# Attention spread over the scan's steps, with V stationary in column tiles and identity streams ahead of each S transposed

### Which function is being tuned?

```python
def decoder(x, ctx):
    h = layernorm(x)
    q, k, v = bitlinear(h, w_q), bitlinear(h, w_k), bitlinear(h, w_v)      # 16 heads of 32
    s = where(causal, q @ k.T / sqrt(32), -1e30)
    x = x + bitlinear(softmax(s) @ v, w_o)
    u = silu(conv(in_proj(ctx)));  dt_lo, B, C = x_proj(u)
    delta = softplus(dt_proj(dt_lo));  A = -exp(A_log)                     # 16 states a channel
    for t in range(512):
        state = state * exp(delta[t] * A) + delta[t] * u[t] * B[t]
        y[t] = state @ C[t]
    x = x + (y + D * u) * silu(layernorm(x).T)
    return x + experts(layernorm(x))                                       # 8 experts, top 2
```

### What does the change do?

- The projections, the maxima and their transposition of turn t+1 are done during turn t, and for turn 0 ahead of the loop. They share one bank (`ps_x`) in a row, two or three tiles of scores at a time (`FILLS`).
- The scores transposed are made for two heads at once, in two banks. Each multiply uses only the 32 rows of its head, from q and k unmasked; the copies of q masked to one head are gone, and so is their mask.
- Ahead of each such pair TensorE multiplies 512 columns of `xqT` by the identity into each of the two banks; the scores then overwrite them.
- In the product with V, V (33 columns) is stationary and the probabilities stream. Two heads stand in two column tiles of one bank. The result is transposed, so ScalarE copies it to SBUF and TensorE transposes it back.
- The eight pairs stand at the steps of `S_STEP` and `PV_STEP`. The state's accumulation runs on into the next turn's first three steps.
- C has 4 buffers in place of 8, and VectorE's half of the products with B moves to other steps.

```diff
-MAX_STEP = [[m for m in range(16) if 1 + m // 3 == n] for n in range(NST)]
-AT_STEP = [[i for i in range(16) if 8 + i // 2 == n] for n in range(NST)]
-QZ_STEP = {3: [0], 4: [1], 10: [2], 12: [3]}
-DVE_DBU = [1, 3, 5, 7, 9, 11, 13, 15]
+FILLS = [(hh, qts) for hh in range(HG) for qts in ((0, 2), (1,), (3,))]
+FILL_STEP = {5: [0], 6: [1, 2], 7: [3], 8: [4], 10: [5, 6], 11: [7, 8], 12: [9], 13: [10], 14: [11]}
+S_STEP = {1: 0, 2: 1, 4: 2, 6: 3, 8: 4, 9: 5, 11: 6, 13: 7}
+PV_STEP = {2: 0, 3: 1, 5: 2, 7: 3, 9: 4, 10: 5, 12: 6, 14: 7}
+DVE_DBU = [3, 4, 5, 9, 10, 11, 12, 13]
...
                     def scores_t(j):
+                        kt, w = j % TB, S - j % TB * P
...
+                        pe.wait_ge(exp_done, it * 16 + 2 * j + 2)
+                        heads = [slice((j // TB * 2 + q) * HD, (j // TB * 2 + q + 1) * HD) for q in range(2)]
+                        for q in range(2):
+                            mm(ps_s[q][:], identB[:], xqT[:, q, 0:S], start=True, stop=False, skip_group_check=True)
+                        for q, r in enumerate(heads):
+                            mm(ps_s[q][:, 0:w], kf[r, c, kt * P:(kt + 1) * P], qf[r, c, kt * P:S],
+                               start=True, stop=False, skip_group_check=True)
+                        for q, r in enumerate(heads):
+                            mm(ps_s[q][:, 0:w], shift[r], mT[r, c, kt * P:S], start=False, stop=False, skip_group_check=True)
+                        for q in range(2):
+                            last = mm(ps_s[q][:, 0:P], identB[:], maskK[:], start=False, stop=True, skip_group_check=True)
+                        last.then_inc(st_ps, 1)
...
                     def values(j):
-                    for qt in range(kt, TB):
-                        last = mm(ps_o[hh % 2][:, qt * (HD + 1):(qt + 1) * (HD + 1)], pT[:, i % NPT, (qt - kt) * P:(qt - kt + 1) * P],
-                                  vf[:, kt, hh], start=kt == 0 and qt == 0, stop=kt == qt, skip_group_check=True)
+                        for q in range(2):
+                            last = mm(ps_o[q * 64:q * 64 + HD + 1, kt * P:S], vf[:, c, kt, j // TB * 2 + q],
+                                      pT[:, j % 2, q, 0:S - kt * P], start=kt == 0, stop=kt == TB - 1, skip_group_check=True)
+                        last.then_inc(pv_done, 1)
...
                     for n in range(NST):
+                        if n == 0:
+                            project_q(nx)
+                        if n == 1:
+                            project_k(nx)
+                        if n in PV_STEP:
+                            values(PV_STEP[n])
+                        if n in S_STEP:
+                            scores_t(S_STEP[n])
...
+                        for i in FILL_STEP.get(n, [])[:1]:
+                            fill(nx, i)
                         accumulate(n - LAG)
```

More of the change, by code:

```diff
@@ L152, in decoder_layer @@
         dt_wc = take("dt_wc", [XR, P], F32, 512)
-        mT = take("mT", [P, S], BF16, KB)
-        o = 60 * KB
+        mT = take("mT", [P, 2, S], BF16, 2 * KB)
+        mhl = take("mhl", [P, TB, HG, HD], BF16, KB)
+        o = max(o, 60 * KB)
         xqT = take("xqT", [P, KT, TOK], BF16, 16 * KB)
@@ L197, in decoder_layer @@
         onesB = take("onesB", [P, P], BF16, 256)
[L198 removed]
         Cs = [take(f"Cs{s}", [P, S], F32, 2 * KB) for s in range(AHEAD)] + Cs
         Bs = [take("Bs0", [P, S], F32, 2 * KB)] + [at(f"Bs{s}", (118 + 2 * s) * KB, [P, S], F32) for s in range(1, AHEAD)] + Bs
[L201 removed]
+        shift = take("shift", [P, P], BF16, 256)
         par = take("par", [P, NG, DC + 3 + NST], F32, 384)
@@ new lines, in _, with exponentials, heads_copy @@
+            attend_m(0, 0)
+            def exponentials(it, j, c):
+                w = S - j % TB * P
+                act.wait_ge(st_ps, it * NPAIR + j + 1)
+                act.wait_ge(pv_done, it * NPAIR + j + 1)
+                for q in range(2):
+                    nc.scalar.activation(pT[:, j % 2, q, 0:w], ps_s[q][:, 0:w], ACT.Exp).then_inc(exp_done, 1)
+            def heads_copy(it, p):
+                act.wait_ge(pv_done, it * NPAIR + (p + 1) * TB + 2)
+                act.wait_ge(home_ps, it * 2 + p + 1)
+                for q in range(2):
+                    ins = nc.scalar.activation(oT[q * 64:q * 64 + HD + 1], ps_o[q * 64:q * 64 + HD + 1], ACT.Copy)
+                ins.then_inc(oT_done, 1)
@@ L739, in _, with y_out @@
+            def y_out(it):
+                act.wait_ge(y_acc, it * NST + LAG + NHC)
                 apart(act, act_steps)
                 nc.scalar.activation(uy[:, it], ps_y[:], ACT.Copy).then_inc(y_ev, 1)
+            with act.Fori(0, TURNS // 2) as pair:
+                for c in range(2):
+                    it = pair * 2 + c
+                    g = it % NG
+                    for n in range(NST):
+                        if n == NST - 2:
+                            act.wait_ge(dt_done, it + 2)
+                        act.wait_ge(scan_done, it * NST + n + 2 - NDA + 1 + NDB)
+                        nx = it if n < NST - 2 else it + 1
+                        apart(act, act_steps)
+                        nc.scalar.activation(ps_dA[(n + 2) % NDA][:], delta[:, c if n < NST - 2 else 1 - c], ACT.Exp,
+                                             scale=negA[:, nx % NG, (n + 2) % NST:(n + 2) % NST + 1]).then_inc(dA_done, 1)
+                        if n == 0:
+                            act.wait_ge(dt_done, it + 1)
+                            apart(act, act_steps)
+                            nc.scalar.activation(Du[:], uy[:, it + 1], ACT.Identity,
+                                                 scale=par[:, g, DC + 2:DC + 3]).then_inc(Du_done, 1)
+                        if n == 1:
+                            nc.scalar.activation(dt_wc[:], dt_w[:, bass.ds((it + 1) % NG * P, P)], ACT.Copy).then_inc(dtw_ev, 1)
+                            attend_q(it + 1, 1 - c)
+                        if n == 2:
+                            attend_k(it + 1, 1 - c)
+                        if n == LAG:
+                            y_out(it)
+                            attend_v(it + 1, 1 - c)
+                        if n == 7:
+                            act.wait_ge(y_acc, it * NST + LAG + 3 + NHC)
+                        for part in SOFT_STEP.get(n, []):
+                            softplus_mid((it + 1) % NG, it + 2, 1 - c, part)
+                        if n in OT_STEP:
+                            heads_copy(it, OT_STEP[n])
+                        if n in S_STEP:
+                            exponentials(it, S_STEP[n], c)
+                    act.wait_ge(du_done, it + 2)
+                    act.wait_ge(dBu_dve, it * NDV + 2 * NDV)
+                    nc.scalar.activation(ps_du[:], du[:, 1 - c], ACT.Copy).then_inc(dup_done, 1)
+                    attend_m(it + 1, 1 - c)
+                    heads_copy(it, 1)
@@ L929, in _ @@
             pe.wait_ge(wt_done, 4)
+            pe.wait_ge(f_inev, NB * NG + 2)
+            pe.wait_ge(f_rowev, NB + 1)
             pe.wait_ge(vf_ones, 1)
[L931 to L939, removed]
-                        last = mm(ps_y[:, t * P:(t + 1) * P], hC[:, n % NHC, t * P:(t + 1) * P], identF[:],
-                                  start=n == 0 and t == 0, stop=n == NST - 1, is_transpose=True, skip_group_check=True)
-                    last.then_inc(y_acc, 1)
-                def scores(m):
-                    hh, qt = m // TB, m % TB
-                    if m == 0:
-                        pe.wait_ge(q16_done, it + 1)
-                        pe.wait_ge(k16_done, it + 1)
-                    elif m == 1:
-                        pe.wait_ge(v_ev, it + 1)
-                    elif m == 2:
-                        pe.wait_ge(o_ev, it * HG + 2)
-                    else:
-                        pe.wait_ge(max_done, it * 16 + m - 2)
@@ new lines, in project_q, with project_k @@
+            def project_q(t):
+                pe.wait_ge(mT_ev, t)
+                pe.wait_ge(dt_abs, t)
+                for k in range(KT):
+                    last = mm(ps_x[:], wT[:, 0, k, bass.ds(t % NG * P, P)], xqT[:, k, bass.ds(t % TURNS // NG * S, S)],
+                              start=k == 0, stop=k == KT - 1)
+                last.then_inc(q_ps, 1)
+            def project_k(t):
+                pe.wait_ge(q_ev, t + 1)
+                for k in range(KT):
+                    last = mm(ps_x[:], wT[:, 1, k, bass.ds(t % NG * P, P)], xqT[:, k, bass.ds(t % TURNS // NG * S, S)],
+                              start=k == 0, stop=k == KT - 1)
+                last.then_inc(k_ps, 1)
@@ new lines, in project_v, with fill @@
+            def project_v(t):
+                pe.wait_ge(k_ev, t + 1)
+                for u in range(TB):
+                    for k in range(KT):
+                        last = mm(ps_x[:, u * P:(u + 1) * P], xqT[:, k, bass.ds(t % TURNS // NG * S + u * P, P)],
+                                  wT[:, 2, k, bass.ds(t % NG * P, P)], start=k == 0, stop=k == KT - 1)
```

(189 more changed lines are left out.)

263 lines of the change are left out of this document (72 added, 191 removed).

### Where does the old version spend its time?

One profiled execution on the slowest core, in us unless ns is written; L12 is line 12 of the kernel. 1 busy time (PEld: TensorE's weight loads), 2 busy tenths in 40 slices (PEclk: granted clock), 3 DMA queues, 4 the chain that ended last, 5 costly groups with the idle time before them and its releaser, 6 DMA issues.

```text
span 1490.7 us, 25447 instructions
## 1 busy us (share of the span) xinstructions
PE 1141.4 (77%) x6504; PEld 749.6 (50%) x6505; DVE 890.6 (60%) x1507; ACT 657.9 (44%) x1176; POOL 669.8 (45%) x554
## 2 busy tenths in 40 slices
PE   3677897997998889799898888965640299999940
PEld 1233655665665565566566556543440166666620
DVE  5995577567557657756755765767757433333335
ACT  4565545555555454455455555433447422222200
POOL 0005775676677577567667757700006400000025
PEclk9687968978886896897689699686755599999985
DMA  9804766676776566677556667452443323323238
GB/s 344 294 8 115 157 174 155 152 169 165 149 147 168 143 160 172 157 150 167 161 135 164 168 145 157 135 211 106 144 125 120 137 74 84 84 84 83 78 104 263
DMA packets 119492, 220.24 MB, mean 148 GB/s; under 512 B 13376, under 2 KB 22080, under 8 KB 119472
## 3 DMA queue, kind: packets, MB, share of 16 engines
q1 hardware_dynamic: 106432, 188.81, 49.3%
q0 software_dynamic: 5120, 16.78, 3.5%
q10 hardware_dynamic: 7920, 14.42, 2.5%
HBM read 186.68 MB, written 33.29 MB: 148 GB/s over the span
## 4 chain that ended last, share of the span: by engine, by line
PE 61%; DVE 16%; issue 13%; ACT 4%; POOL 3%; DVEq 1%; DMA 1%; ACTq 1%; SPq 0%; POOLq 0%
PE bank L974 12%; PE bank L987 8%; PE bank L940 7%; PE bank L1154 5%; PE bank L1136 5%; PE bank L1137 5%; PE bank L958 4%; DVE h L1300 3%; PE bank L977 3%; PE bank L960 2%; POOL o_r L572 2%; PE bank L1037 2%; DVE mx L1311 2%; DVE dBu L1283 1%; PE bank L1124 1%
## 5 line engine op out<-in xcount | busy, mean ns | idle before, releaser
L516 POOL TENSOR_TENSOR hC<-h,Cs 128x512 f32<-128x512 f32 x256 | 324.0, 1268 | 260.8 <-DVE h L1300 256.1
L1300 DVE TENSOR_TENSOR_SCAN h<-bank,dBu 128x512 f32<-128x512 f32 x256 | 307.7, 1212 | 35.5 <-ACT bank L696 33.6
L696 ACT ACTIVATE bank<-delta,negA 128x512 f32 x256 | 177.0, 691 | 216.9 <-DVE h L1300 216.9
L974 PE MATMUL bank<-qz,kf 128*128 128x512 f32 (+3 forms) x512 | 214.5, 503 | 14.4 <-issue 14.4
L940 PE MATMUL bank<-identF,hC 128*128 128x128 f32 x1024 | 191.3, 322 | 0.0
L733 ACT ACTIVATE pT<-bank 128x512 f32<-128x512 f32 (+3 forms) x256 | 111.8, 437 | 175.2 <-PE bank L977 173.6
L987 PEld LDWEIGHTS bank<-vf,pT 128*128 128x128 f32 x1280 | 173.9, 195 | 1.3
L987 PE MATMUL bank<-vf,pT 128*128 128x33 f32 x1280 | 170.3, 266 | 0.0
L509 POOL TENSOR_TENSOR dBu<-du,Bs 128x512 f32<-128x512 f32 x128 | 162.3, 1268 | 9.7 <-POOL delta L495 3.1
L940 PEld LDWEIGHTS bank<-identF,hC 128*128 128x128 f32 x1024 | 145.6, 177 | 21.7 <-issue 21.7
L572 POOL DMA_INDIRECT o_r<-slots_y,slot x32 | 32.9, 1029 | 272.2 <-DMA slots_y<-e_y 262.7
(11 more groups left out here) (211 smaller groups left out, 1780.7 us busy)
## 6 DMA issues: line engine op xcount, KB each, us to landing
Bs<-bc_rows SPq DMA_DIRECT2D x256, 256.0 KB, 4.0
Cs<-bc_rows SPq DMA_DIRECT2D x256, 256.0 KB, 4.7
slots_x<-zeros SPq DMA_DIRECT2D x1, 9984.0 KB, 35.0
e_x<-slots_x SPq DMA_DIRECT2D x39, 256.0 KB, 3.1
slots_y<-e_y ACTq DMA_DIRECT2D x39, 256.0 KB, 3.4
wg<-in_wg_t SPq DMA_DIRECT2D x8, 704.0 KB, 9.3
wu<-in_wu_t SPq DMA_DIRECT2D x8, 704.0 KB, 8.8
w_stage<-in_w_attn_t SPq DMA_DIRECT2D x4, 1024.0 KB, 9.3
```

The lines of the kernel that those rows point to most:

```text
L516: nc.gpsimd.tensor_tensor(hC[:, n % NHC], h[:, n % NH], Cs[n % NCC][:], ALU.mult).then_inc(hC_done, 1)
L696: nc.scalar.activation(ps_dA[(n + 2) % NDA][:], delta[:, nx % 2], ACT.Exp, scale=negA[:, nx % NG, (n + 2) % NST:(n + 2) % NST + 1]).then_i ...
L974: mm(ps_sc[i % 2][:, 0:w], kf[:, kt * P:(kt + 1) * P], qz[hh % 2][:, kt * P:S], start=True, stop=False, skip_group_check=True)
L1300: v.tensor_tensor_scan(h[:, n % NH], ps_dA[n % NDA][:], dBu[:, n % NDB], 0.0, ALU.mult, ALU.add).then_inc(scan_done, 1)
```

### What were the times without the change?

| what | value |
|---|---|
| time, median of 3 runs | 1496.79 us (1492.35 to 1497.84) |
| time of the profiled execution, its span | 1492.56 us, 1490.7 us |
| granted TensorE clock, mean over the span | 0.801 |
| busy over the span: TensorE, VectorE, GpSimd, ScalarE | 77%, 60%, 45%, 44% |
| chain that ended last: TensorE, VectorE, issue | 61%, 16%, 13% |
| starts of the first and the last of the loop's 256 scans | 128.8 us, 972.9 us |

### What was expected?

TensorE was taken to bound the kernel: 36 to 40 us of work, 44 us a turn with waits, saves 16 x 9 = 144 us; the first turn gives back about 18: 1370 us, 8 in 10 between 1285 and 1470.

### Did it help?

Slower: a run takes 10.6% more time than it did.

The changed kernel took 1651.12 us (median of 4 runs, 1650.11 to 1655.91) against 1494.97 us (median of 4): 1.106 times as long, 95% interval 1.103 to 1.109. It is slower by 156 us, where 1370 us had been forecast.

What follows compares the result with a forecast made beforehand.

Steps and rivals of the forecast that it cites:

- The step that failed: In the loop: TensorE no longer waits for maxima, then exponentials; with waits 44 us a turn at a mostly full clock.
- The estimate of 36 to 40 us of TensorE work a turn: In the loop: TensorE's transposes, scores, values, shift and masks, identity streams and projections sum to 36 to 40 us a turn.
- scores and values: TensorE's multiplies in a turn: scores 9 us (7 if two heads' tiles overlap), values by the same columns 7 to 9.
- projections, maxima and output transposes: TensorE's remaining work in a turn of the loop, put at 8 us at the full clock.
- The rival: Spread work leaves gaps in each step, the clock falls: up to 72 us a turn, or about 58, some 1595; slower 0.13.
- The identity streams: New TensorE work in each turn of the loop: 16 streams of 0.21 us, 3.4 us in all.
- the first turn's attention: Now ahead of the loop and serial, it gives back about 18 us of the gain.
- a saving from 9 to 7 us a turn: TensorE's scores, 5,120 columns a turn: 9 us, or 7 if two heads' tiles overlap.

### Why was the prediction wrong?

**The main cause.** The loop is slower because three engines wait for one another in a ring, each working its program in order. VectorE, which must do one scan for every step, waits for tiles that TensorE makes in one shared bank (`ps_x`); TensorE comes to them late, since it waits for ScalarE's exponentials and for ScalarE to empty the same bank; and ScalarE waits for the scan. Per turn of the loop these waits are 27.1, 11.1 and 30.0 us, where they were 14.6, 2.7 and 14.1, and a turn takes 61.4 us for 53.0. With VectorE's reads of the row maxima and of the finished heads turned to a constant tile, so that it waits for neither, and all of TensorE's work left in, the kernel took 1427.5 us (one run) for 1651.1, and TensorE's wait for the exponentials fell from 6.2 to 2.0 us a turn with it. With the reads for the maxima alone turned it took 1542.1 us (median of four runs, 1520.7 to 1561.9). These runs show what the waits cost the changed kernel. They are no fair match for the kernel before, which keeps 14.6 us of such waits in each turn.

**The step that failed** is "so TensorE no longer waits for the maxima and then for the exponentials ... with waits I expect 44 us a turn at a mostly full clock". The forecast weighed each engine's work, at 36 to 40 us a turn for TensorE, and took the waits as a small addition and the clock as full. TensorE's wait of 2.3 us a turn for the finished maxima did go. But one as long came in its place, 2.3 us until ScalarE has taken the transposed maxima out of the shared bank, and the wait for exponentials, of which the kernel before shows none, is 6.2 us a turn. In all a turn took 61.4 us, TensorE being busy in 49.6 at a clock of 0.73 and idle in 11.8. Of the 17 us above the forecast some 13 are the lower clock and 4 idle time (estimates, with 36.2 us as the work at the full clock). The forecast also passed over the shared bank: 12 fillings of one or two score tiles each (not two or three), three projections, two transpositions of heads, dt and the maxima's transposition pass through the shared bank in each turn, and each has to be read before the next is made. TensorE stands 5.5 us a turn until it is emptied. In the kernel before, the maxima had three banks in turn, and VectorE waited 3.3 us a turn for their tiles; in the changed one it waits 14.6.

**The work was sized well in its sum, the clock was not.** The estimate of 36 to 40 us of TensorE work a turn at the full clock stands: busy time times clock gives 36.2. Part of that is luck, since errors in its terms offset each other: by the busy time of their lines times 0.73, a rough estimate, scores and values came to 11 us where 14 to 18 were forecast, and projections, maxima and output transposes to 12 where 8 were. But the granted clock was 0.73 and not nearly 1, so that the work took 49.6 us. The clock moved with the waits. After 2.2 us in which TensorE was busy 0.84, it dropped from 1.00 to 0.52 for the next 10 us; with two of VectorE's waits taken away it was 0.93 in the loop for the same work. So a wait cost twice here: as idle time, and in the clock of the work behind it. The Trainium skill, in "TensorE: Matmul & The Clock Gate", section "A second HAM failure mode: psum-queue depth-cycling", tells of a kernel whose short idle times between groups of matmuls, as it cycled through PSUM banks, made the clock swing between its two levels; this trace agrees on the swing, with 1.00 and 0.52 on either side of an idle stretch.

**The rival came nearest.** The forecast named a way to be wrong: idle gaps at each step that lower the clock, at about 58 us a turn and 1595 us, or up to 72 us a turn, with 0.13 for slower. The measured 61.4 us has this mechanism, and by the estimate above it is the larger part of the miss. What the rival did not name is where the gaps come from, the waits on one another of the three engines.

**The identity streams are neutral.** They were priced at 3.4 us a turn, 16 of 0.21. Two of them took 1.06 us at half the clock, so about 0.26 each at the full one. Without them the work fell by 3.6 us (49.4 us busy at 0.66 is 32.6, for 36.2), the clock fell from 0.73 to 0.66, and the time was 1653 us for 1651, which is no difference: its runs lay between 1643 and 1662.

**Ahead of the loop** the first turn's attention was forecast at 18 us; the first scan started 18.9 us later.

**What stays open.** Why TensorE comes late to the tiles is shown only in part. Moving the score tiles and one transposition of the heads to the front of TensorE's step, with all work left in, won 54 us (1597.3 us), so their place in its order is one reason; moving ScalarE's copies ahead of its wait won nothing (1656.0 us in one run). That the single bank is another is likely, from the 5.5 us a turn in which TensorE waits for it to be emptied, but not isolated: no run gave the tiles a second bank, all eight being in use. How much of the 224 us is idle time and how much clock is worked out from busy times, not isolated by a run.

### What carries over to other kernels?

Before spreading dependent work over the steps of a loop, follow the waits around: if an engine that must turn once a step reads in order what another makes late in its own step, and that other waits for a third which waits for the first, they close to a ring, however little work each engine has. Here the busiest engine had 50 us of work in a turn of 61. Look at the order of work within a step; here it alone was worth 54 us. Work put in only to keep the clock up has to earn its own time: here the streams raised the clock from 0.66 to 0.73 and the time stayed the same.

### What did the runs show of the hardware?

Two heads' scores in separate row tiles took the time of one. At the half clock, four passes of 512 columns for two heads took 2.08 us, where one head's two passes on the full array had taken 2.05 us at the same clock. The next row is the changed kernel's timeline:

```profile
548.34 2.08 PE L1066 MATMUL bank<-qf,kf 32*128 32x512 f32 x4
```

The forecast had left open whether they overlap, and allowed a saving from 9 to 7 us a turn; the 128.2 us of these multiplies in all are 8.0 us a turn at a clock of 0.73, or, as an estimate, 5.8 at the full one. The Trainium skill, in "TensorEngine Tiling (Array Packing)", section "Key Properties", states that different tiles can work in parallel, and this row agrees. Its section "PSUM Bottleneck" warns that tiling does not speed up the emptying of PSUM; here TensorE waited 5.5 us a turn for one bank to be emptied, and VectorE 27.1 us a turn for it to be filled.
